# A fused decoder layer on one core: ternary weights by ScalarE's Sign, and three of the scan's injections on GpSimd

## The diff under test

The clip on GpSimd goes; ScalarE's last weight pass is Sign of the rounded value less the constant, where it was Identity. The injections of units 17, 19 and 27 move from VectorE to GpSimd: B's rows are written to DRAM beside C's, a DMA spreads the row over the partitions in SBUF (`brow`), and the result goes to an SBUF buffer, from which the scan reads. TensorE no longer spreads B's row for these three. ScalarE waits for scan 27 before it writes into the space of the last buffer. On GpSimd, injection 17 follows the product of unit 15, 19 that of unit 17, and 27 that of unit 25.

```diff
-        bc_dram = nc.dram_tensor("bc_dram", (DS, BT), F32).ap()
+        bc_dram = nc.dram_tensor("bc_dram", (BC, BT), F32).ap()
...
+        by_pool = (17, 19, 27)
+        xbuf = {17: prod[:, 0:2, :].rearrange("p m w -> p (m w)")}
+        for i in by_pool[1:]:
+            xbuf[i] = wqkv_sb[:].rearrange("p a b -> p (a b)")[:, 0:2 * BANK]
+        brow = prod[:, 5, :]
+
+        def by_dve(i):
+
+            return i + 1 - sum(1 for k in by_pool if k <= i)
...
-                sp.dma_start(bc_dram[:, cols(c)], c_rows[DS:BC, cols(c)]).then_inc((s_bcd0, s_bcd1)[c], 16)
+                sp.dma_start(bc_dram[:, cols(c)], c_rows[:, cols(c)]).then_inc((s_bcd0, s_bcd1)[c], 16)
...
+                if i in by_pool:
+                    if by_pool.index(i) >= 1:
+                        sp.wait_ge(s_xinj, by_pool.index(i))
+                    sp.dma_start(brow, bc_dram[n:n + 1, cols(c)].to_broadcast([P, BANK])).then_inc(s_brow, 16)
                 if i >= RING:
                     sp.wait_ge(s_cs, i - RING + 1)
                 sp.dma_start(c_ring[:, i % RING, :],
-                             bc_dram[n:n + 1, cols(c)].to_broadcast([P, BANK])).then_inc(s_crow[i % RING], 16)
+                             bc_dram[DS + n:DS + n + 1, cols(c)].to_broadcast([P, BANK])).then_inc(s_crow[i % RING], 16)
...
-                    pe.wait_ge(s_dbu, i)
+                    pe.wait_ge(s_dbu, by_dve(i - 1))
...
-                    b_row(j + 1)
+                    if j + 1 not in by_pool:
+                        b_row(j + 1)
...
             def weight_out(i):
-                act.wait_ge(s_wclip, i + 1)
-                act.activation(wq[:, i, :], wraw[:, i, :], ACT.Identity, bias=nmagic[:]).then_inc(s_wq, 1)
+                act.wait_ge(s_wround, i + 1)
+                act.activation(wq[:, i, :], wraw[:, i, :], ACT.Sign, bias=nmagic[:]).then_inc(s_wq, 1)
...
                 if i == 28:
                     o_out(3)
+                    act.wait_ge(s_scan, 28)
                     rounded(0)
                     rounded(1)
...
-            def weight_clip(i):
-                pool.wait_ge(s_wround, i + 1)
-                pool.tensor_scalar(wraw[:, i, :], wraw[:, i, :], MAGIC + 1.0, MAGIC - 1.0, ALU.min,
-                                   ALU.max).then_inc(s_wclip, 1)
+            def inject(i):
+                pool.wait_ge(s_brow, 16 * (by_pool.index(i) + 1))
+                pool.tensor_tensor(xbuf[i].rearrange("p (h t) -> p h t", h=HALF), du[:, :, cols(i // DS)],
+                                   brow.unsqueeze(1).to_broadcast([P, HALF, BANK]), ALU.mult).then_inc(s_xinj, 1)
...
-                if i in (15, 16, 17):
-                    weight_clip(i - 15)
+                if i == 15:
+                    pool.wait_ge(s_ot, 2)
+                    inject(17)
+                if i == 17:
+                    pool.wait_ge(s_qkp, 4)
+                    inject(19)
+                if i == 25:
+                    inject(27)
...
             def scan(i):
                 dve.wait_ge(s_decay, i + 1)
                 if i >= STATES:
                     dve.wait_ge(s_cs, i - STATES + 1)
-                dve.wait_ge(s_dbu, i + 1)
-                dve.tensor_tensor_scan(state[:, i % STATES, :], decay[:, i % 2].rearrange("p h b s -> p (h b s)"), inj(i),
-                                       0.0, ALU.mult, ALU.add).then_inc(s_scan, 1)
+                if i in by_pool:
+                    dve.wait_ge(s_xinj, by_pool.index(i) + 1)
+                else:
+                    dve.wait_ge(s_dbu, by_dve(i))
+                dve.tensor_tensor_scan(state[:, i % STATES, :], decay[:, i % 2].rearrange("p h b s -> p (h b s)"),
+                                       xbuf[i] if i in by_pool else inj(i), 0.0, ALU.mult, ALU.add).then_inc(s_scan, 1)
...
-                    if i + 1 < UNITS:
+                    if i + 1 < UNITS and i + 1 not in by_pool:
                         inject(i + 1)
```

More of the change, by code:

```diff
@@ L155, in build @@
             sem, ["s_xin", "s_tap", "s_conv", "s_u", "s_qkv", "s_qkv_sb", "s_qkp", "s_qkp_sb", "s_xdbl", "s_dtlo"])
-        s_high, s_rest, s_mid, s_low, s_crows, s_bcd0, s_bcd1 = map(
-            sem, ["s_high", "s_rest", "s_mid", "s_low", "s_crows", "s_bcd0", "s_bcd1"])
+        s_high, s_rest, s_mid, s_low, s_crows, s_brow, s_bcd0, s_bcd1 = map(
+            sem, ["s_high", "s_rest", "s_mid", "s_low", "s_crows", "s_brow", "s_bcd0", "s_bcd1"])
         s_dt, s_dt_sb, s_soft, s_du0, s_du1, s_ddiag, s_zero = map(
@@ L163, in build @@
             sem, ["s_ot", "s_ot_sb", "s_oproj", "s_res1", "s_var", "s_rstd", "s_nmr1", "s_x1", "s_sz"])
-        s_wabs, s_wtot, s_wscale, s_winv, s_wround, s_wclip, s_wq = map(
-            sem, ["s_wabs", "s_wtot", "s_wscale", "s_winv", "s_wround", "s_wclip", "s_wq"])
+        s_wabs, s_wtot, s_wscale, s_winv, s_wround, s_xinj, s_wq = map(
+            sem, ["s_wabs", "s_wtot", "s_wscale", "s_winv", "s_wround", "s_xinj", "s_wq"])
         s_brep, s_dbu, s_decay, s_scan, s_cs, s_cs_dve, s_sum = map(
@@ L511, in _ @@
             pe.wait_ge(s_xqt, 1)
-            pe.wait_ge(s_dbu, UNITS)
+            pe.wait_ge(s_dbu, by_dve(UNITS - 1))
             gate_mm(0)
@@ L1113, in inject @@
                     dve.wait_ge(s_crows, 1)
-                dve.wait_ge(s_brep, i + 1)
+                dve.wait_ge(s_brep, by_dve(i))
                 if i >= 2:
```

## What the kernel has to compute

```python
x = _layernorm(x + attn(x, weight_qkv, weight_out))
x = _layernorm(x + ssm(ctx_1024, z=x, ...))
x = _layernorm(x + ffn(x, w_gate, w_up, w_down))

# in ssm: DS = 16 states for each of DI = 256 channels
def step(state, xs):
    d_t, B_t, C_t, u_t = xs
    dA = jnp.exp(d_t[..., None] * A)
    state = state * dA + (d_t * u_t)[..., None] * B_t[:, None, :]
    y_t = jnp.einsum('ben,bn->be', state, C_t)
    return (state, y_t)

# in ffn
def _quant_weight(w):
    scale = jnp.mean(jnp.abs(w)) + EPS
    wq = jnp.clip(jnp.round(w / scale), -1.0, 1.0)
    return (wq, scale)
```

## Where the time went without the edit

| | |
|---|---|
| Median of 3 runs | 198.89 us |
| The profiled execution's own time | 200.5 us |
| Its span | 198.5 us |
| VectorE busy | 177.5 us (89%), 208 instructions |
| TensorE busy | 159.1 us (80%), 600 |
| ScalarE busy | 149.4 us (75%), 228 |
| GpSimd busy | 135.7 us (68%), 130 |
| Scan, L1125, x32 | 72.8 us, 2279 ns each |
| Injection, L1117, x32 | 39.1 us, 1223 ns each |
| Product with C, L931, x32 | 74.7 us, 2338 ns each |

### Profiler output for the unedited kernel

How to read it: one execution, slowest core, us unless ns; L and a number is a source line. 1 busy time by engine, 2 the same in 40 slices (tenths; PEclk the granted TensorE clock), 3 DMA queues, 4 the chain that set the end, 5 groups by cost and what they waited for, 6 DMA issues and landing times.

```text
span 198.5 us, 2042 instructions
## 1 busy us (share of the span) xinstructions
PE 159.1 (80%) x600; PEld 83.6 (42%) x600; DVE 177.5 (89%) x208; ACT 149.4 (75%) x228; POOL 135.7 (68%) x130
## 2 busy tenths in 40 slices
PE   7876899999999659969695696489999855979480
PEld 7222345443356324435462141186544432544460
DVE  1598989989999999989999999969999889799983
ACT  6598998469999514999999298663987389788660
POOL 7000069756799689998999999994787255088833
PEclk9999999999999979999999699969999995799979
DMA  5999263221111311211111232121100000001012
GB/s 145 340 434 423 104 200 107 56 104 54 55 59 53 99 60 48 63 53 53 53 53 64 64 83 58 54 88 68 54 0 2 0 0 0 3 0 53 26 53 79
DMA packets 7977, 16.70 MB, mean 84 GB/s; under 512 B 1016, under 2 KB 2304, under 8 KB 7456
## 3 DMA queue, kind: packets, MB, share of 16 engines
q1 hardware_dynamic: 7968, 16.59, 24.7%
HBM read 15.47 MB, written 1.11 MB: 84 GB/s over the span
## 4 chain that ended last, share of the span: by engine, by line
PE 27%; DVE 25%; POOL 24%; issue 12%; ACT 11%; POOLq 0%; DVEq 0%; ACTq 0%
POOL cs L931 12%; PE p_y L321 10%; DVE state L1125 7%; DVE cs L1268 3%; POOL wraw L938 3%; PE p_g L341 3%; ACT decay L645 3%; DVE p_b L1117 3%; DVE hmax L1273 2%; POOL prod L908 2%; DVE delta L1093 2%; POOL prod L914 2%; PE p_b L240 2%; PE p_g L376 2%; PE p_y L251 1%
## 5 line engine op out<-in xcount | busy, mean ns | idle before, releaser
L931 POOL TENSOR_TENSOR cs<-state,c_ring 128x1024 f32<-128x1024 f32 (+1 forms) x32 | 74.7, 2338 | 35.7 <-DMA c_ring<-bc_dram 21.8
L1125 DVE TENSOR_TENSOR_SCAN state<-decay,p_b 128x1024 f32<-128x1024 f32 x32 | 72.8, 2279 | 1.0 <-ACT decay L645 0.9
L321 PE MATMUL p_y<-cs,ident 128*128 128x512 f32 x128 | 62.8, 617 | 1.6 <-DVE y L1176 1.6
L645 ACT ACTIVATE decay<-delta,a_neg 128x510 f32<-128x510 f32 x64 | 42.3, 709 | 4.9 <-DVE state L1125 4.8
L1117 DVE TENSOR_TENSOR p_b<-du,p_g 128x1024 f32<-128x1024 f32 x32 | 39.1, 1223 | 4.7 <-PE p_g L302 3.4
L321 PEld LDWEIGHTS p_y<-cs,ident 128*128 128x128 f32 x128 | 25.1, 198 | 22.4 <-issue 18.0
L302 PE MATMUL p_g<-bc,sel 96*128 96x512 bf16 x32 | 12.6, 393 | 11.4 <-DVE p_b L1117 10.4
L828 ACT ACTIVATE state<-cs,magic,hr 128x1024 f32<-128x1024 f32 (+1 forms) x9 | 10.1, 1140 | 4.8 <-DVE hr L1287 4.8
L341 PE MATMUL p_g<-ident,prod 128*128 128x128 f32 x72 | 10.7, 310 | 3.2 <-POOL prod L914 2.3
L1037 POOL TENSOR_SCALAR wraw<-state 128x1024 bf16<-128x1024 f32 x7 | 7.3, 1043 | 8.5 <-ACT state L828 8.5
L341 PEld LDWEIGHTS p_g<-ident,prod 128*128 128x128 f32 x72 | 10.1, 220 | 6.6 <-issue 4.0
(11 more groups left out here) (178 smaller groups left out, 277.7 us busy)
## 6 DMA issues: line engine op xcount, KB each, us to landing
c_ring<-bc_dram SPq DMA_DIRECT2D x32, 256.0 KB, 3.1
xt_sb<-xt SPq DMA_DIRECT2D x2, 512.0 KB, 6.8
x_sb<-x SPq DMA_DIRECT2D x1, 1024.0 KB, 8.4
wraw<-wgate SPq DMA_DIRECT2D x1, 1024.0 KB, 10.5
wraw<-wup SPq DMA_DIRECT2D x1, 1024.0 KB, 12.4
wraw<-wdown SPq DMA_DIRECT2D x1, 1024.0 KB, 14.4
out<-decay SPq DMA_DIRECT2D x8, 128.0 KB, 1.9
wqkv_sb<-wqkv SPq DMA_DIRECT2D x1, 768.0 KB, 5.9
```

The lines of the kernel that those rows point to most:

```text
L321: mm = pe.matmul(p_y[:, cols(h)], ident[:], cs[:, i % CSLOTS, cols(h)], start=(n == 0), stop=(n == DS - 1))
L645: ins = act.activation(decay[:, k, h, :, 1:S], delta[:, h, cols(c)].rearrange("p (b s) -> p b s", b=2)[:, :, 1:S], ACT.Exp, scale=a_neg[:, ...
L931: pool.tensor_tensor(cs[:, k, 0:n * BANK].rearrange("p (h t) -> p h t", h=n), state[:, b, 0:n * BANK].rearrange("p (h t) -> p h t", h=n), ...
L1125: dve.tensor_tensor_scan(state[:, i % STATES, :], decay[:, i % 2].rearrange("p h b s -> p (h b s)"), inj(i), 0.0, ALU.mult, ALU.add).then_ ...
```

## Forecast, written ahead of the run

Between 84 and 138 us VectorE, ScalarE and GpSimd each bound some units in turn, then TensorE carries the chain. The terms sum to 0 to 0.2 us gained: 198.8 us, range 197.8 to 199.9 us.

## On the chip

The kernel now needs 3.2% more time.

The kernel after takes 205.4 us (median of 4 runs, 204.11 to 206.33), the kernel before 199.25 us (4 runs): a ratio of 1.032, 95% interval 1.027 to 1.038. It is 6.15 us slower.

The account below looks back on a forecast made before the run.

Parts of the forecast that it names:

- VectorE loses three injections of 1.23 us, 3.7 us: Injections 17, 19 and 27 leave VectorE, 3.7 us less work, but at places where something else decides.
- That saved injections bring nothing, because something else decides: Dropping injections 17 and 19 only lengthens VectorE's wait for ScalarE before scan 18; dropping 27 lengthens injection 28's wait.
- That GpSimd's injection 27 ends near 134.1 us, just before scan 27 is due at 134.7: At unit 27, GpSimd's moved injection should end near 134.1 us, just before scan 27 was due at 134.7 us.
- That the freed GpSimd time runs out against the scans: GpSimd nets about 2 us free, but can lead no further than the scans; last attention product gains 0 to 0.2 us.
- The rival for slower, table loads for Sign: Without a table shared with Exp, three ScalarE passes each bring two 1.28 us loads: near 200.5 us; slower's chance 0.14.
- That from injection 28 on TensorE carries the chain "unchanged": After injection 28's wait for TensorE's row 28, and injection 27 near 134.1 us, TensorE carries the chain, unchanged.
- 1.74 and about 1.2 more: Injection 28's 1.74 us wait for TensorE's row 28, behind turning the last attention product, grows by about 1.2 us.

## Afterwards

### Why the prediction was wrong

The forecast was no change, 198.8 us, and 199.9 us at most; the kernel took 205.4 us. The main cause of the measured 6.15 us is that the three scans whose injections moved to GpSimd read both inputs from SBUF, and that such a scan and a GpSimd operation reading SBUF exclude one another. Two kernels that differ only in where the three decays lie (with three passes of 0.16 us that zero their first columns) show it: with the decays in SBUF, as in the kernel after, 205.81 us, 1.034 of the kernel before; with them in PSUM 200.12 us, 1.001 of it. Both spread B's row 27 on TensorE again. Every other part of the change was in both.

Point by point:

- **"VectorE loses three injections of 1.23 us, 3.7 us": the failed step.** The term counted what left VectorE. The sum has no term for the scans, so it put their change at nothing and gave no reason, although the diff changes their second input from `inj(i)` in PSUM to `xbuf[i]` in SBUF. They took 4.34, 4.34 and 3.58 us in place of 2.28, 5.4 us more. A scan with two SBUF inputs beside an idle GpSimd took 2.29 us; beside a running product it took up to 4.35 us, ending about 2.15 us after the product did. GpSimd was busy for 13.7 of the 16 us from 84 to 100 us and for all of the 8 us from 128 to 136 us, and each of the three scans met an operation of it. The Trainium skill, "SBUF — State Buffer", section "Who interferes with whom", says that a VectorE instruction with two SBUF inputs contends with a GpSimd instruction that reads SBUF, and that the one that issues second blocks until the first is done. By that rule the traces agree in both directions: the scan started second was held by up to 2.06 us, and where the scan of unit 1 was given two SBUF inputs and started first, GpSimd's first two products took 6.28 us in place of 4.67.
- **That saved injections bring nothing, because something else decides: right.** With the decays in PSUM and B's row 27 spread again, and three injections fewer on VectorE, scan 18 waited 0.86 us for decay 18 on ScalarE and injection 28 waited 1.21 us for TensorE, and the time was 1.001 (0.997 to 1.006) of before.
- **That GpSimd's injection 27 ends near 134.1 us, just before scan 27 is due at 134.7: in time only because TensorE was slow there.** The due time came from a profile in which the turning of the last attention product (16 matmuls of TensorE that transpose it) ran at half the clock for the most part, 3.62 us. In the kernel after, where the turning was as slow, scan 27 did not wait. With the decays in PSUM and the row spread, the turning took 2.02 us, scan 27 was due sooner and waited 1.11 us for the injection:

```profile
133.58 2.29 DVE L1159 TENSOR_TENSOR_SCAN state<-p_b,wqkv_sb 128x1024 f32<-128x1024 f32 x1 [1.11 <-POOL wqkv_sb L962]
```

From scan 15 to scan 31 that kernel took 66.60 us, with Sign as the only change 65.53; their times are both 1.001 of before.
- **That the freed GpSimd time runs out against the scans: right.** Without the clip, 5.7 us of GpSimd, and with nothing moved, the time was 1.001 (0.996 to 1.006) of before.
- **The rival for slower, table loads for Sign: did not happen.** ScalarE's Sign pass took 2.00 us where Identity took 1.99, and both kernels have 11 table loads in all. No load stands beside the Sign pass, as these rows of the kernel after show:

```profile
97.35 2.00 ACT L686 ACTIVATE wq<-wraw,nmagic 128x2048 bf16<-128x2048 f32 x1
99.24 1.33 ACT L660 ACTIVATE decay<-delta,a_neg 128x510 f32<-128x510 f32 x2
```

- **That from injection 28 on TensorE carries the chain "unchanged": wrong, and hidden under the first.** After injection 28 VectorE carried the chain in the held scan. And TensorE was no longer the same. One row of B that TensorE no longer spread let a sum run sooner and lengthened TensorE's idle time ahead of the last attention product from 2.29 to 4.1 us; injection 28 waited 3.17 us for TensorE, where the prediction had 1.74 and about 1.2 more. In both kernels without the row the 16 matmuls after it then took 3.75 us and the granted clock was 0.50, 1.2 GHz; in four of the six kernels that had it they took 2.02 us at 1.00, in one 2.75 us. The Trainium skill, "TensorE: Matmul & The Clock Gate", section "What's actually happening", has the throttled clock as the default that activity releases; the traces agree as far as the fall after the longer idle time goes. The row is not the only thing that decides it: the sixth, the profiled execution of the kernel before, had the row, idled 2.29 us, and still needed 3.62 us. Restoring the row cut the time from 203.53 us (1.022 of the kernel before run beside it, 1.011 to 1.033) to 200.12 us (1.001) when the decays were in PSUM, and not at all, 205.4 and 205.81 us, while the scans were held.

The two costs do not add. While the scans are held, an earlier injection 28 only makes scan 27 wait for GpSimd's injection and then for its next product. How much of the row's 3.4 us is the clock alone stays open: the stretch from scan 15 to scan 31 differs by only 1.72 us between the profiles without and with the row, both with the decays in PSUM, all of it between the starts of scans 26 and 28 (11.13 and 9.35 us), and they were 2.5 us apart already at scan 15, where the edit does nothing.

That GpSimd's injections come late was a rival with something in it: in the kernel after, scans 17 and 19 waited 0.50 and 0.54 us for them. But with the decays in PSUM and the row spread such waits are there too (0.48 us at scan 17, 1.11 us at scan 27), at 1.001 of before.

### What to carry to other kernels

When an operation moves from one engine to another, look at what its consumers read afterwards. GpSimd handed its result over in SBUF, and that turned a one-input reader on the critical engine into a two-input one, which cost more (5.4 us on three scans) than the whole move could save (3.7 us). The Trainium skill, "GPSIMD Engine Reference", section "1. Specifications", gives "None" as GpSimd's PSUM access; no run here shows that. If the hand-over must be in SBUF, put the consumer's other operand in PSUM: three decays written there brought the scans back to 2.28 us for three ScalarE passes of 0.16 us.

An instruction dropped from TensorE can also cost: it may have been what held later work back and kept the idle time ahead of a critical group short, as B's row 27 did (2.29 us of idle time with it, 4.1 without).

### What the runs showed of the hardware

As far as these runs go, a VectorE scan with two SBUF inputs and a GpSimd operation that reads SBUF take turns, whichever comes first. Eleven such scans, in four kernels, started beside a running GpSimd operation and took 2.50 to 4.35 us; the one beside an idle GpSimd took 2.29 us. Ten of the eleven met an operation that has a row of its own in the timeline, and each of the ten ended 2.14 to 2.16 us after it.

The kernel before already held what is probably a mark of this. Its last product is split, and VectorE's half, 512 columns from two SBUF inputs beside a running GpSimd product, is this row of its timeline:

```profile
150.57 0.89 DVE L1256 TENSOR_TENSOR cs<-state,c_ring 128x512 f32<-128x512 f32 x1
```

VectorE operations of the same size with one input in PSUM took 0.66 to 0.69 us, and a product of 1,024 columns from two SBUF inputs beside an idle GpSimd took 1.23 us, no more than one with an input in PSUM. GpSimd's own half took 1.72 us, where another of its products of 512 columns took 1.27. No run changed this operation. Read as a hint, it would have told what the three scans were about to meet.
